# Weights of later stages land ahead in a room of their own and are split in the tail of the stage in front

### What is the reference?

```python
x = x + _L0_xattn_ref(_layernorm(x), ctx_1024, ctx_1024, ...)   # 16 heads, rotary, causal and windowed
x = x + _L0_ffn_ref(_layernorm(x), ...)                         # 8 experts, top 2, ReLU
x = x + _L1_xattn_ref(_layernorm(x), ctx_1024, ctx_1024, ...)   # linear attention, 16 heads
x = x + _L1_ffn_ref(_layernorm(x), ...)                         # weights in three values, inputs in 8 bits
x = x + _L2_xattn_ref(_layernorm(x), ctx_1024, ctx_1024, ...)   # 16 heads, causal, products in bfloat16
x = x + _L2_ffn_ref(_layernorm(x), ...)                         # depth 2: local attention, then GELU layer
x = x + _L3_xattn_ref(_layernorm(x), ctx_1024, ctx_1024, ...)   # one head of 256
x = x + _L3_ffn_ref(_layernorm(x), ...)                         # 8 experts, top 2, gated
```

### What was edited?

- A room in SBUF, allocated once, holds the weights of the next attention. They are loaded into it during the stage in front: those of attention 0 behind the constants, those of the linear attention at the end of the first experts, those of attention 2 at the start of the quantised layer, those of the one-headed attention at the end of layer 2. The attentions read (or cast) them from there and have no loading block. During the local attention the room serves for other tiles.
- The weights of the local attention and of the GELU layer are split in the last steps of the stage in front; the raw weights land in the place of the low parts, which are written over them. The two splitting blocks are gone.
- The norm ahead of the local layers leaves its block: attention 2 normalises each sequence one and two steps after its output was added.
- The multi-head attentions: exponentials 5 steps behind the scores in place of 3, what follows them two steps later, two buffers of turned queries in place of one, and on VectorE the addition of the output ahead of the other work of a step.
- The quantised layer: lag 3 in place of 2, three buffers of hidden rows in place of two, another order of the weight rounding, and one of its three absolute sums on VectorE.

```diff
+    def place(self):
+        return -(-self.nc.sbuf_base // 32) * 32
+    def at(self, place, name, shape, dt=F32):
+        return self.nc.alloc_sbuf_tensor_at(f"{self.name}_{name}", shape, dt, offset=place)
+    def landing(self, name, shape):
+        place = self.place()
+        low = self.sb(f"{name}_low", shape, F32R)
+        return low, self.at(place, f"{name}_raw", shape)
...
-    LAG = 3
+    LAG = 5
...
-        self.qT, self.qmT = (s.sb(n, [P, self.CHUNKS, SEQ], self.dt) for n in ("qT", "qmT"))
+        self.qT, self.qmT = [s.sb(f"qT{i}", [P, self.CHUNKS, SEQ], self.dt) for i in range(2)], s.sb("qmT", [P, self.CHUNKS, SEQ], self.dt)
...
-        to = self.kT[b % 2] if keys else self.qT
+        to = (self.kT if keys else self.qT)[b % 2]
         if keys:
             act.wait_ge(self.keys_turned, n)
             if b >= 2:
                 act.wait_ge(self.less_max, self.PAIRS * (b - 1))
         else:
             act.wait_ge(self.queries_turned, n)
-            if b:
-                act.wait_ge(self.scores_done, 2 * self.PAIRS * (b - 1) + 2 * self.PAIRS * (half + 1) // self.halves)
+            if b >= 2:
+                act.wait_ge(self.scores_done, 2 * self.PAIRS * (b - 1))
...
+class Ahead:
+    def __init__(self, s, name, room, parts):
+        self.landed, self.parts, at = s.sem(f"{name}_landed"), parts, 0
+        self.tiles = []
+        for shape, _ in parts:
+            columns = int(np.prod(shape))
+            tile = room[:, at:at + columns]
+            self.tiles.append(tile.rearrange("p (a b) -> p a b", a=shape[0]) if len(shape) == 2 else tile)
+            at += columns
+    def load(self, sp):
+        for tile, (_, src) in zip(self.tiles, self.parts):
+            sp.dma_start(tile, src).then_inc(self.landed, 16)
+    def arrive(self, sp):
+        sp.wait_ge(self.landed, 16 * len(self.parts))
...
-def cross_attention(nc, x, C, D, layer, rounded):
+def cross_attention(nc, x, C, D, layer, rounded, ahead, local=None):
...
-                for to, src in pairs:
-                    sp.dma_start(to, src).then_inc(sem["weights"], 16)
-                sp.wait_ge(sem["weights"], 16 * len(pairs))
+                if rounded:
+                    sp.dma_start(keep[:], D["mask_if1"]).then_inc(sem["mask_landed"], 16)
+                    local_weights.load(sp, D, 0)
+                ahead.arrive(sp)
...
-        NORMALISE, TURN_O, OUT = (9, 13), 14, 21
-        FIRST, LAST = STATS, N + PAIRS
+        FLIP_Q, FLIP_K = ((-3,), (-2,)) if rounded else ((-3, 0), (-1, 2))
+        NORMALISE, TURN_O, OUT = (11, 15), 16, 21
+        FIRST, LAST = STATS, N + PAIRS + 2
+        SPLIT = N + 2
...
-        AGAIN, VALUES = 2, 5
+        AGAIN, VALUES = 2, 7
...
+                    if rounded and (i := step - SPLIT) in range(local_weights.PIECES):
+                        local_weights.keep_high(nc, act, i, sem["w_high"])
...
+                def statistics_of_sums(b):
+                    dve.wait_ge(sem["x_ready"], b + 1)
+                    for t in range(2):
+                        ins = nc.vector.bn_stats(y_stats[:, t, :], x[:, 2 * b + t, :])
+                    link(ins)
+                    for t in range(2):
+                        ins = nc.vector.bn_aggr(y_mv[:, t, :], y_stats[:, t, :])
+                    ins.then_inc(sem["y_stats"], 1)
+                    dve.wait_ge(sem["y_stats"], b + 1)
+                def normalise_sums(b):
+                    dve.wait_ge(sem["y_rstd"], b + 1)
+                    for t in range(2):
+                        ins = nc.vector.tensor_scalar(y[:, 2 * b + t, :], x[:, 2 * b + t, :], y_mv[:, t, 0:1],
+                                                      y_rstd[:, t:t + 1], ALU.subtract, ALU.mult)
+                    link(ins)
+                for step in range(FIRST, LAST + 4):
                     if 0 <= step < N:
                         att.maxima(nc, dve, link, step, C)
+                    if rounded and (b := out_due(step - 2)) is not None:
+                        statistics_of_sums(b)
+                    if rounded and (b := out_due(step - 3)) is not None:
+                        normalise_sums(b)
+                    if rounded and (i := step - SPLIT) in range(local_weights.PIECES):
+                        local_weights.keep_low(nc, dve, i, sem["w_high"])
...
-        wq, wkv, wo = s.sb("wq", [P, KD, DIM]), s.sb("wkv", [P, KD, 2 * DIM]), s.sb("wo", [P, KD, DIM])
-        bq, bkv, bo = s.sb("bq", [P, KD]), s.sb("bkv", [P, 2 * DIM]), s.sb("bo", [P, DIM])
+        wq, wkv, wo, bq, bkv, bo = ahead.tiles
...
-        load_block(nc, s, [(wq[:], D["L1_wqT"]), (wkv[:], D["L1_wkvT"]), (wo[:], D["L1_woT"]),
-                           (bq[:], D["L1_bq_col"]), (bkv[:], D["L1_bkv"].partition_broadcast(P)),
-                           (bo[:], D["L1_bo"].partition_broadcast(P)), (dropped[:], D["mask_bk1"])])
...
+                if following is not None:
+                    following.load(sp)
...
-    LAG = 2
+    LAG = 3
+    BUFS = 3
     HALF = INNER // BANK
-    STATS, APPLY, PEAK, QUANT, TURN, KEEP = -6, -5, -4, -3, -2, -1
+    STATS, APPLY, PEAK, QUANT, TURN, KEEP = -8, -7, -6, -5, -3, -2
...
-        h = s.sb("h", [P, 2, INNER])
+        h = s.sb("h", [P, BUFS, INNER])
...
+            @block.sync
+            def _(sp):
+                following.load(sp)
...
-                absolute_sum(1)
                 round_weight(0)
                 round_weight(1)
-                absolute_sum(2)
...
-                        if t >= 2:
-                            act.wait_ge(sem["h_turned"], t - 1)
-                        nc.scalar.activation(hq[:, t % 2, :], h[:, t % 2, :], ACT.Copy, bias=-ROUND).then_inc(sem["hq_ready"], 1)
+                        if t >= BUFS:
+                            act.wait_ge(sem["h_turned"], t - BUFS + 1)
+                        nc.scalar.activation(hq[:, t % BUFS, :], h[:, t % BUFS, :], ACT.Copy, bias=-ROUND).then_inc(sem["hq_ready"], 1)
...
+                nc.vector.tensor_reduce(sums[:, 1:2], raws[1], AX_X, ALU.add,
+                                        apply_absolute_value=True).then_inc(sem["summed_by_vector"], 1)
...
-        loaded = s.sem("loaded")
-        with ExitStack() as front:
-            g = Stage(nc, front, "n2")
-            ln = LayerNorm(g, TILES, out=y)
-            link_sem = g.sem("link")
-            with nc.Block() as block:
-                def parts(t):
-                    return [x[:, t, :]]
-                @block.sync
-                def _(sp):
-                    pairs = weights.pairs(D, 0)
-                    for to, src in pairs:
-                        sp.dma_start(to, src).then_inc(loaded, 16)
-                    sp.wait_ge(loaded, 16 * len(pairs))
-                @block.gpsimd
-                def _(pool):
-                    ln.root(nc, pool, C["minus_half"])
-                @block.vector
-                def _(dve):
-                    link = chain(dve, link_sem)
-                    ln.statistics(nc, link, parts)
-                    ln.apply(nc, dve, parts)
-            g.again()
-        s.again()
+        cross_attention(nc, x, C, D, 2, True, ahead, (y, weights))
         with nc.Fori(0, DEPTH) as layer:
-            local_attention(nc, C, y, weights, H, HD, gelu_weights.pairs(D, layer))
-            gelu_ffn(nc, C, y, gelu_weights, FT, weights.pairs(D, layer + 1))
+            local_attention(nc, C, y, weights, H, HD, gelu_weights, gelu_weights.pairs(D, layer), room)
+            gelu_ffn(nc, C, y, gelu_weights, FT, weights, weights.pairs(D, layer + 1))
         with nc.Block() as block:
+            @block.sync
+            def _(sp):
+                following.load(sp)
...
+class SplitWeights:
+    def signals(self):
+        return self.landed, self.split
+    def keep_high(self, nc, act, i, done):
+        high, low, raw = self.pieces[i]
+        self.arrive(act)
+        nc.scalar.copy(high, raw).then_inc(done, 1)
+    def keep_low(self, nc, dve, i, high_done):
+        high, low, raw = self.pieces[i]
+        dve.wait_ge(high_done, i + 1)
+        self.arrive(dve)
+        nc.vector.tensor_tensor(low, raw, high.bitcast(F32), ALU.subtract).then_inc(self.split, 1)
+        dve.wait_ge(self.split, i + 1)
...
+        self.wqkvH, self.woH = s.sb("wqkv_high", [P, KD, 3 * INNER], F32R), s.sb("wo_high", [P, INNER // P, DIM], F32R)
+        self.wqkvL, self.wqkv = s.landing("wqkv", [P, KD, 3 * INNER])
+        self.woL, self.wo = s.landing("wo", [P, INNER // P, DIM])
...
-        with nc.Block() as block:
-            @block.scalar
-            def _(act):
-                for k in range(KD):
-                    nc.scalar.copy(wqkvH[:, k, :], wqkv[:, k, :]).then_inc(w_high, 1)
-                nc.scalar.copy(woH[:], wo[:]).then_inc(w_high, 1)
-            @block.vector
-            def _(dve):
-                link = chain(dve, link0)
-                nc.vector.memset(hH[:, 1, 0:1].bitcast(F32), 0.0)
-                nc.vector.memset(hL[:, 1, 0:1].bitcast(F32), 0.0)
```

(124 more changed lines are left out.)

178 lines of the change are left out of this document (106 added, 72 removed).

### What did one profiled run look like?

One profiled execution on the slowest core, in us unless ns is written; L12 is line 12 of the kernel. 1 busy time (PEld: TensorE's weight loads), 2 busy tenths in 40 slices (PEclk: granted clock), 3 DMA queues, 4 the chain that ended last, 5 costly groups with the idle time before them and its releaser, 6 DMA issues. The chain is left out here.

```text
span 2487.2 us, 38135 instructions
## 1 busy us (share of the span) xinstructions
PE 1837.8 (74%) x13026; PEld 1453.1 (58%) x13042; DVE 1477.9 (59%) x4085; ACT 1116.2 (45%) x2318; POOL 648.3 (26%) x517
## 2 busy tenths in 40 slices
PE   3988758883754657746887697778769878499997
PEld 2555547782442324424665476556547656399997
DVE  2655555663556647756767454577755522578886
ACT  0333315661136546635655333565543233166664
POOL 1000014763540010014332110433301111045553
PEclk8988858996877868868999798899979989599999
DMA  3000017873100010020000100000010011367773
GB/s 93 14 6 6 19 47 207 201 172 102 43 21 0 1 47 15 2 75 1 1 1 1 36 0 19 21 1 1 1 37 0 2 56 34 130 218 219 228 223 78
DMA packets 51712, 147.88 MB, mean 59 GB/s; under 512 B 10824, under 2 KB 25680, under 8 KB 47440
## 3 DMA queue, kind: packets, MB, share of 16 engines
q1 hardware_dynamic: 33872, 121.50, 14.4%
q0 software_dynamic: 17664, 24.13, 5.8%
HBM read 124.63 MB, written 20.97 MB: 59 GB/s over the span
## 5 line engine op out<-in xcount | busy, mean ns | idle before, releaser
L1795 DVE TENSOR_TENSOR f_weights_low<-f_weights_raw,f_weights_high 128x1024 fp32r<-128x1024 f32 (+2 forms) x115 | 171.4, 1491 | 72.3 <-ACT f_weights_high L1714 71.5
L1672 PE MATMUL f_bank<-f_x_high,f_weights_high 128*128 128x256 f32 x690 | 204.5, 296 | 10.1 <-DVE f_weights_low L1795 5.4
L1672 PE MATMUL f_bank<-f_x_low,f_weights_high 128*128 128x256 f32 x690 | 199.9, 290 | 0.0
L1672 PE MATMUL f_bank<-f_x_high,f_weights_low 128*128 128x256 f32 x690 | 199.4, 289 | 0.0
L351 ACT ACTIVATE x_probsT<-x_scores_turned 128x768 f32<-128x768 f32 (+1 forms) x128 | 98.8, 772 | 161.3 <-PE x_scores_turned L304 81.1
L1563 POOL DMA_INDIRECT f_rows_got<-rows,f_source x92 | 136.1, 1479 | 131.6 <-DVE f_target L1879 89.7
L506 ACT ACTIVATE a_probs<-a_masked,a_negmax 128x128 f32<-128x128 f32 (+1 forms) x256 | 113.4, 444 | 120.9 <-DVE a_negmax L494 120.9
L1714 ACT CAST f_weights_high<-f_weights_raw 128x1024 fp32r<-128x1024 f32 (+2 forms) x115 | 145.2, 1264 | 6.3 <-DMA f_weights_raw<-in_L_experts 5.3
L1672 PEld LDWEIGHTS f_bank<-f_x_high,f_weights_high 128*128 128x128 f32 x690 | 137.5, 199 | 11.1 <-issue 6.9
L1672 PEld LDWEIGHTS f_bank<-f_x_low,f_weights_high 128*128 128x128 f32 x690 | 137.5, 199 | 0.0
L1672 PEld LDWEIGHTS f_bank<-f_x_high,f_weights_low 128*128 128x128 f32 x690 | 137.0, 199 | 0.0
(11 more groups left out here) (450 smaller groups left out, 5674.9 us busy)
## 6 DMA issues: line engine op xcount, KB each, us to landing
f_weights_raw<-in_L_experts SPq DMA_DIRECT2D x23, 1408.0 KB, 6.9
f_weights_raw<-in_L_experts SPq DMA_DIRECT2D x23, 768.0 KB, 6.0
f_weights_raw<-in_L_experts SPq DMA_DIRECT2D x23, 514.0 KB, 4.0
f_weights_raw<-in_L_experts SPq DMA_DIRECT2D x23, 512.0 KB, 4.9
x_ctxT<-in_ctxT SPq DMA_DIRECT2D x36, 256.0 KB, 2.7
f_wqkv<-in_L_wqkv SPq DMA_DIRECT2D x3, 1536.0 KB, 6.5
rows<-f_ln_out SPq DMA_DIRECT2D x8, 512.0 KB, 2.7
w_ffn_weights<-in_L_ffn SPq DMA_DIRECT2D x4, 768.0 KB, 4.3
```

Of the source, the lines that this page charges most:

```text
L1672: ins = nc.tensor.matmul(bank[:, f % 2 * BLOCK:(f % 2 + 1) * BLOCK], a[b % 2][:, at:at + P], m[:, b % 2, k, :], start=(k == 0 and i == 0), ...
L1795: nc.vector.tensor_tensor(wL[b % 2][:, columns], raw[b % 2][:, columns], wH[b % 2][:, columns].bitcast(F32), ALU.subtract).then_inc(sem["w ...
```

### What were the times without the change?

| | |
|---|---|
| time, median of 3 runs | 2495.21 us (2482.58 to 2495.24) |
| time of the profiled execution | 2489.09 us |
| its span | 2487.2 us |
| granted TensorE clock, mean | 0.86 of full speed |
| TensorE matmul busy | 1837.8 us (74%) |
| VectorE busy | 1477.9 us (59%) |
| ScalarE busy | 1116.2 us (45%) |
| GpSimd busy | 648.3 us (26%) |

### What was predicted before the run?

Where stages begin, no engine's throughput was taken as the limit: TensorE stands still while weights land or are split. Terms of 20, 16, 21, 18 and zero sum to 75 us saved, giving 2420 us, between 2385 and 2460.

### What happened to the run time?

Run time went down by 3.2%.

The changed kernel takes 2410.4 us (2404.95 to 2414.42) against 2493.19 us for the kernel before on the same chip: a ratio of 0.9675, with a 95% interval from 0.9637 to 0.9712. That is 82.8 us less. The profiled executions differ by as much: spans of 2487.2 and 2404.8 us.

What follows compares the result with a forecast made beforehand.

Steps and rivals of the forecast that it cites:

- the zero for the two attentions: Longer lag of the two multi-head attentions: two more steps in each tail against fewer waits, put at zero.
- Norm and first split: Ahead of the local layers: the 25.0 us block moves into the second attention, whose tail grows about 5 us; 20 us won.
- The other splits: Second attention split and two GELU splits: some 6 us each won beside TensorE work, less 2 for an unused split; 16 us.
- Four starts: Four stage starts each lose one load, estimated at 5 to 6 us of a stretch like the 20.0 us one; 21 us.
- The quantised layer: A third buffer and one more step of lag remove most of TensorE's 24.8 us wait for rounded rows; 18 us.
- The way to slower: VectorE's new order and lag five hold up TensorE in 128 attention steps, 0.7 us each: 90 us, 2510 us; slower 0.03.

### Why was the prediction right?

The forecast was 2420 us, 75 us less, by time in which engines stood still at the ends of stages and in the quantised layer; measured were 2410.4 us, 82.8 less, with all engines about as busy as before (TensorE 1831.3 us, before 1837.8). The main cause is the one named: waits, and most of them where one stage ends and the next begins. By the traces the quantised layer gave 30.2 us, the local attentions and GELU layers 21.4, the starts of four stages 19.4, and the second attention with the norm and the split behind it 12.2. That the sum came out so near is in part luck: one term was 8 us too large, another 12 us too small, and the zero for the two attentions hides a loss of 30.7 us. Term by term:

- **Norm and first split, 20 us expected: about 12.** From the last row maximum of the second attention to the start of the local attention it took 38.1 us before and 26.2 after. The block fell away as expected, but the tail grew by twelve and not by five. It is not the splits that fill it: with them moved to a block of their own the tail took 24.2 us where it took 24.8, and the block came on top (32.4 us in all in place of 26.2). Some 4 us of it is the longer lag (21.9 us in place of 26.2 with the lag of before), and 3 us the norm of the last sequence, which now stands behind its addition; the rest was not located.
- **The other splits, 16 us expected: 17.** Put back into blocks of their own, they cost 4.1, 8.5 and 4.2 us, and the one that the last layer makes for nobody another 8.9, which in the tail costs nothing that shows. The kernel with all the splits in blocks took 2451.2 us, 40.8 more; 31.9 of them stand in the stretches that hold a split. That VectorE has room beside TensorE held in the GELU layers; in the local attentions a split of 1.6 us delays the next piece of a chain of short steps, and the tail grew from 16.2 to 19.1 us.
- **Four starts, 21 us expected: about 19.** They measured 4.0, 6.6 and 3.7 us, and the fourth 5.1 us: its loads now run beside an addition, and from the end of that addition to the stage's first matmul it took 5.4 us in place of 10.5. These gains are read from the traces and were not undone; over the nine profiles of kernels with the change the first start gains 2.6 to 4.0 us and the fourth 4.7 to 5.3, and the two others repeat within 0.3 us. Not foreseen was that the first experts grew by 4.9 us, where six loads for the next stage now run beside the last additions: GpSimd's longest wait for one of them to land was 6.8 us, with the loads asked for later 3.4 us. The kernel was no faster for it (2414.6 us).
- **The quantised layer, 18 us expected: 30.** The mechanism was right and the term too small. I counted the 24.8 us that TensorE waited for rounded rows and left out the 18.5 us that it waited, four times, for rounded inputs, which the same list of waits shows and which the diff takes up by moving the input's steps. With the lag alone put back the kernel took 2435.5 us (25.1 more) and this layer 15.8 us more; with the input's steps alone put back 2433.95 us (23.6 more) and this layer 17.1 us more. The third buffer, which I named first, does nothing: 2413.95 us without it.
- **The two multi-head attentions, put at zero: 2.9 us in the first, and the steps of the second unchanged (176.0 and 175.7 us).** The number was near and the reason wrong. It was not tail against waits; it was two large parts that cancel. With the lag of before, the steps that were moved with it back in their place and all else of the change, the kernel took 2383.75 us: the longer lag with these steps cost 15.5 us in the first attention and 15.2 in the second. With the output's addition put back to the end of VectorE's step besides, the first attention took 269.7 us in place of 256.2: at the short lag the new order gained 13.5 us there. In the second attention the second query buffer may have gained something (194.0 us without it, 186.7 with it, in one profile each).
- **The way to slower, 90 us lost in the 128 steps of the attentions, was half true.** The lag and what was moved with it lost 30.7 us there, 0.24 us a step and not 0.7. The other half, the new order on VectorE, went the other way.

What the longer lag does is shown in part. The same matmuls were busy for 230.2 and 146.5 us with the lag of five and for 221.1 and 133.3 us with three, at a granted clock of 0.90 and 0.82 against 0.93 and 0.87; TensorE is busy for 22.4 us less where the two attentions take 30.7 us less. The granted clock is a mean over stretches at 2.4 GHz and at 1.2 GHz. In the second attention TensorE waits for other things with the lag of five than with three. These are the longest of its waits in the middle of that attention, with five and then with three (total us, times, longest):

```profile
PE x_scores L300 <- DVE x_peak L335: 15.8, 16, 1.5
PE x_work L1045 <- DVE x_ln_out L1034: 10.0, 6, 2.1
PE x_scores L300 <- ACT x_qmT L278: 2.1, 7, 0.7
```

```profile
PE x_scores L300 <- ACT x_qmT L278: 16.0, 23, 1.1
PE x_scores L300 <- ACT x_kT L258: 5.3, 7, 0.8
PE x_work L1045 <- DVE x_ln_out L1034: 4.7, 4, 1.2
```

With five it waits for VectorE's row maxima (x_peak) and normalised rows (x_ln_out), with three for ScalarE's copies of queries and keys (x_qmT, x_kT). The sum of all its listed waits hardly differs, 30.5 us in 149 us and 27.3 us in 135 us. Yet over 140 us of the steps the granted clock is 0.87 with five and 0.95 with three. So more waiting in all is not what lowered the clock there. The Trainium skill ("TensorE: Matmul & The Clock Gate", section "Loop structure matters more than you think") says that the loop nest decides whether matmuls stay at the fast clock. The two attentions agree in part: the same instructions in another order differ by 0.03 and 0.05 of clock; but the second attention, in the same order and with nearly the same waits (30.5 and 28.8 us), also ran at 0.82 in one profile and at 0.76 in another. Which of the moved steps brings these waits on, and what lowers the clock in either attention, was not tried and stays open.

### What carries over to other kernels?

A stage that begins with its own loads, norms and weight splits pays for them while TensorE stands still; see whether the tail in front has room. Here that gave some 43 us (12, 17 and 19 us, less the 4.9 that the first experts grew by). Count every wait that a diff touches, not the longest alone: two waits of one layer were worth 16 and 17 us, and they added up. And a term put at zero may hide two that cancel: undo the parts singly, because here one of them (a lag of five in place of three, with the steps moved along with it) cost 27 us of what the rest gained.

### What was not expected of the hardware?

- Where less waiting went with a higher clock, it paid twice. In the quantised layer TensorE's busy time for the 16 tiles fell from 65.11 to 57.01 us, at a granted clock of 0.81 and 0.88; in the first attention it fell from 230.2 to 221.1 us with the shorter lag, at 0.90 and 0.93. The work was the same; more of it ran at 2.4 GHz and less at 1.2 GHz. That the waits are the cause is not shown: in the second attention the clock rose from 0.82 to 0.87 with nearly the same sum of waits.
- Code that two kernels share took different times in them: the second attention, unchanged, took 201.8 to 202.4 us in four profiles (granted clock 0.82 in three of them) and 207.9 us in a fifth (0.76). The first attention, unchanged, took 270.8 to 271.7 us in four profiles and 276.7 and 278.7 us in two. Differences of a few us in one stage of one profile are not to be read.
